# Moving the front's elementwise passes of a quantised feed-forward from VectorE to GpSimd

### What does this kernel compute?

```python
def _activation_quant(x):
    scale = 127.0 / jnp.clip(jnp.max(jnp.abs(x), axis=-1, keepdims=True), EPS_ACT)
    return jnp.clip(jnp.round(x * scale), -128, 127) / scale
...
def _bitlinear(x, w, b):
    xn = _layer_norm(x)
    xq = _activation_quant(xn)
    wq = _weight_quant(w)
    return jnp.einsum('bsd,fd->bsf', xq, wq) + b
...
h = _bitlinear(x, w1, b1)           # w1: 2048 x 512
h = jax.nn.gelu(h, approximate=False)
return _bitlinear(h, w2, b2)        # w2: 512 x 2048
...
x = x + _L0_ffn_ref(_layernorm(x, axis=-1), L0_ffn_w1, L0_ffn_b1, L0_ffn_w2, L0_ffn_b2)
```

### What was edited?

The five elementwise passes of the front (two normalisations, scale with rounding constant, subtraction of the constant into q1, diagonal matrix) become instructions of GpSimd. VectorE keeps the statistics, the maxima and the small scale values. New semaphores carry the results between the two. On VectorE `heads_back` now stands before `first_norm`, and GpSimd makes the diagonal matrix before q1. GpSimd's 16 turns are unrolled.

```diff
-    LINKS = 17
+    LINKS = 14
...
-        diag_ready = st.sem("diag_ready")
+        diag_ready, xn_again, xn_scaled, scale1_ready = (
+            st.sem(s) for s in ("diag_ready", "xn_again", "xn_scaled", "scale1_ready"))
...
-            for n in range(1, 5):
-                rstd(f_veps, f_rstd, n)
+            def first_apply(n, norm):
+                rstd(f_veps, f_rstd, norm)
+                pool.wait_ge(rstd_ready, norm)
+                if not (isinstance(n, int) and n == 0):
+                    pool.wait_ge(q1_ready, n)
+                pool.tensor_scalar(xn[:, :], x[:, :], f_mom[:, 0, 0:1], f_rstd[:, 0:1], ALU.subtract, ALU.mult).then_inc(x_used, 1)
+
+            def second_apply(n, norm):
+                rstd(f_veps, f_rstd, norm)
+                pool.wait_ge(rstd_ready, norm)
+                pool.tensor_scalar(xn[:, :], xn[:, :], f_mom[:, 0, 0:1], f_rstd[:, 0:1], ALU.subtract, ALU.mult).then_inc(xn_again, 1)
+
+            def round_front(n):
+                pool.wait_ge(scale1_ready, n + 1)
+                pool.tensor_scalar(xn[:, :], xn[:, :], scal1[:, 2:3], ROUND, ALU.mult, ALU.add).then_inc(xn_scaled, 1)
+                if not (isinstance(n, int) and n == 0):
+                    pool.wait_ge(h_done, n * HB)
+                pool.wait_ge(winv_ready, 1)
+                pool.tensor_scalar(diag[:, :], ident[:, :], scal1[:, 2:3], winv[:, 0:1], ALU.mult, ALU.mult).then_inc(diag_ready, 1)
+                pool.wait_ge(xn_scaled, n + 1)
+                pool.tensor_scalar(q1[:, :], xn[:, :], -ROUND, None, ALU.add).then_inc(q1_ready, 1)
+
+            for n in range(2):
+                first_apply(n, 2 * n + 1)
+                second_apply(n, 2 * n + 2)
+                round_front(n)
...
                 if left >= 2:
-                    rstd(f_veps, f_rstd, n + 2)
-                    rstd(f_veps, f_rstd, n + 3)
+                    first_apply(b + 2, n + 2)
+                    second_apply(b + 2, n + 3)
+                    round_front(b + 2)
...
-            over_batches(pool, batch)
+            for b in range(BATCHES):
+                batch(b, BATCHES - 1 - b)
...
-            def first_norm(n, norm):
-                dve.wait_ge(rstd_ready, norm)
-                ins = dve.tensor_scalar(xn[:, :], x[:, :], f_mom[:, 0, 0:1], f_rstd[:, 0:1], ALU.subtract, ALU.mult)
-                ins.then_inc(x_used, 1)
+            def first_norm(n):
                 dve.wait_ge(x_used, n + 1)
                 ch.link(dve.bn_stats(f_stats[:, 0, :], xn[:, :]))
                 norm_moments(f_stats[:, 0, :], f_mom[:, 0, :], f_veps)
 
-            def second_norm(norm):
-                dve.wait_ge(rstd_ready, norm)
-                ch.link(dve.tensor_scalar(xn[:, :], xn[:, :], f_mom[:, 0, 0:1], f_rstd[:, 0:1], ALU.subtract, ALU.mult))
+            def front_magnitude(n):
+                dve.wait_ge(xn_again, n + 1)
+                if not (isinstance(n, int) and n == 0):
+                    dve.wait_ge(diag_ready, n)
+                    dve.wait_ge(hscale_ready, n)
                 ch.link(dve.tensor_reduce(scal1[:, 0:1], xn[:, :], AX.X, ALU.max, apply_absolute_value=True))
-
-            def round_front(n=None):
-                ch.link(scales(scal1))
-                ch.link(dve.tensor_scalar(xn[:, :], xn[:, :], scal1[:, 2:3], ROUND, ALU.mult, ALU.add))
-                if n is not None:
-                    dve.wait_ge(h_done, n * HB)
-                dve.tensor_scalar(q1[:, :], xn[:, :], -ROUND, None, ALU.add).then_inc(q1_ready, 1)
-                dve.tensor_scalar(diag[:, :], ident[:, :], scal1[:, 2:3], winv[:, 0:1], ALU.mult, ALU.mult).then_inc(diag_ready, 1)
+                scales(scal1).then_inc(scale1_ready, 1)
...
                 back_shift(norm + 1)
-                if ahead:
-                    first_norm(b + 2, norm + 2)
                 if not first:
                     heads_back(b - 1)
+                if ahead:
+                    first_norm(b + 2)
                 back_magnitude(b)
                 if ahead:
-                    second_norm(norm + 3)
-                    round_front(b + 2)
+                    front_magnitude(b + 2)
                 back_round(b)
```

More of the change, by code:

```diff
@@ L1340, in _ @@
                 first_norm_statistics(n)
-                first_norm(n, 2 * n + 1)
-                second_norm(2 * n + 2)
-                round_front(n or None)
+                first_norm(n)
+                front_magnitude(n)
                 front_scale(n or None)
```

### Where does the old version spend its time?

How to read it: one execution, slowest core, us unless ns; L and a number is a source line. 1 busy time by engine, 2 the same in 40 slices (tenths; PEclk the granted TensorE clock), 3 DMA queues, 4 the chain that set the end, 5 groups by cost and what they waited for, 6 DMA issues and landing times. The chain is left out here.

```text
span 3414.3 us, 54436 instructions
## 1 busy us (share of the span) xinstructions
PE 3027.6 (89%) x17844; PEld 2191.3 (64%) x17844; DVE 2118.5 (62%) x4069; ACT 1737.3 (51%) x4719; POOL 1558.6 (46%) x1101
## 2 busy tenths in 40 slices
PE   8997999999999992786798898998997889869999
PEld 6775555556555551333677787787876777757777
DVE  5444777777777764887667667767675666542221
ACT  4444666667666664544445444444443777631111
POOL 2222555555555550111477677677787444400000
PEclk9998999999999996898999999999998999979999
DMA  2111000000000003111422322322322211131100
GB/s 87 47 52 41 7 25 12 25 12 25 12 25 12 12 13 130 40 48 48 143 83 83 131 72 99 115 87 84 112 87 77 88 51 52 35 141 37 37 25 13
DMA packets 76091, 198.33 MB, mean 58 GB/s; under 512 B 5792, under 2 KB 7328, under 8 KB 72736
## 3 DMA queue, kind: packets, MB, share of 16 engines
q1 hardware_dynamic: 75936, 196.27, 16.9%
HBM read 162.56 MB, written 33.69 MB: 57 GB/s over the span
## 5 line engine op out<-in xcount | busy, mean ns | idle before, releaser
L1689 POOL TENSOR_TENSOR sb_terms<-sb_terms 128x1040 f32<-128x1040 f32 (+2 forms) x160 | 616.7, 3854 | 260.7 <-DVE sb_terms L1772 253.1
L815 POOL TENSOR_TENSOR ma_probs<-ma_probs,ma_rsum 128x512 f32<-128x512 f32 x512 | 523.0, 1040 | 402.3 <-DVE ma_rsum L835 400.3
L829 DVE TENSOR_REDUCE ma_negmax<-ma_scores 128x1 f32<-128x512 f32 x512 | 342.9, 675 | 135.9 <-PE ma_scores L1024 135.3
L925 ACT ACTIVATE ma_probs<-ma_scores,ma_negmax 128x512 f32<-128x512 f32 x512 | 359.7, 703 | 46.9 <-DVE ma_negmax L829 46.8
L1772 DVE TENSOR_SCALAR sb_terms<-sb_idx,sb_table 128x520 f32<-128x520 int32 x512 | 357.0, 767 | 41.1 <-DMA sb_idx<-in_tm_indices 39.2
L1034 PE MATMUL ma_work<-ma_ident,ma_probs 128*128 128x128 f32 x2048 | 270.8, 275 | 23.7 <-POOL ma_probs L815 17.1
L1034 PEld LDWEIGHTS ma_work<-ma_ident,ma_probs 128*128 128x128 f32 x2048 | 233.7, 141 | 81.7 <-ACT ma_probsT L954 39.0
L1970 PE MATMUL sb_ring<-sb_xnT_high,sb_w_high 128*128 128x512 f32 x512 | 211.9, 414 | 27.0 <-DVE sb_w_low L1729 25.5
L1045 PE MATMUL ma_obank<-ma_probsT,ma_v 128*64 128x512 f32 x1024 | 233.8, 598 | 1.5 <-DVE ma_oT_low L854 1.5
L1970 PE MATMUL sb_ring<-sb_xnT_low,sb_w_high 128*128 128x512 f32 x512 | 206.7, 404 | 0.0
L1970 PE MATMUL sb_ring<-sb_xnT_high,sb_w_low 128*128 128x512 f32 x512 | 206.6, 403 | 0.0
(11 more groups left out here) (379 smaller groups left out, 7741.4 us busy)
## 6 DMA issues: line engine op xcount, KB each, us to landing
sb_w_raw<-in_sb_packs SPq DMA_DIRECT2D x66, 768.0 KB, 4.6
sb_wv_raw<-in_sb_w_quads SPq DMA_DIRECT2D x16, 1024.0 KB, 6.3
sb_idx<-in_tm_indices SPq DMA_DIRECT2D x32, 260.0 KB, 5.1
looked_up<-sb_found SPq DMA_DIRECT2D x32, 260.0 KB, 5.0
tm_row_low<-looked_up SPq DMA_DIRECT2D x5, 1040.0 KB, 12.2
sa_x<-in_x SPq DMA_DIRECT2D x4, 1024.0 KB, 9.3
sa_xres<-in_x SPq DMA_DIRECT2D x4, 1024.0 KB, 7.4
stream<-sa_y SPq DMA_DIRECT2D x4, 1024.0 KB, 5.1
```

Of the source, the lines that this page charges most:

```text
L815: pool.tensor_tensor(probs[:, r, :], probs[:, r, :], rsum[:, r:r + 1].broadcast_to([P, D]), ALU.mult).then_inc(probs_ready, 1)
L829: dve.tensor_reduce(negmax[:, u % KEPT:u % KEPT + 1], scores[u % RING][:, :], AX.X, ALU.max, negate=True).then_inc(negmax_ready, 1)
L925: act.activation(probs[:, r, :], scores[u % RING][:, :], ACT.Exp, bias=negmax[:, r:r + 1], accum_out=sums[:, r:r + 1]).then_inc(exps_ready, 1)
L1689: pool.tensor_tensor(out, left, right, ALU.add).then_inc(sums_made, 1)
```

### What were the times without the change?

| what | value |
|---|---|
| median of three runs | 3417.7 us |
| the profiled execution, time / span | 3416.05 us / 3414.3 us |
| busy over the whole span | TensorE 89%, VectorE 62%, ScalarE 51%, GpSimd 46% |
| VectorE busy from 1500 to 1540 us, in the stage | 34.32 of 40 us |
| TensorE / ScalarE / GpSimd busy in the same stretch | 34.41 / 16.57 / 6.76 us |
| start of the output's instruction (L1354) in two turns that follow each other | 1501.83 and 1518.20 us |
| ScalarE's pass that makes u (L1434), start and duration | 1508.47 us, 2.09 us |
| start of the maximum of u on VectorE (L1326) | 1510.98 us |

### What happened to the run time?

The kernel needs nearly the same time, 0.28% more.

With the change the kernel takes 3427.2 us (median of 8 runs, 3423.2 to 3430.4) against 3417.7 us on the same chips (8 runs, 3414.8 to 3420.4): ratio 1.0028, 95% interval 1.0017 to 1.0039. It is 9.5 us slower; 3408.7 us was forecast.

A forecast was written before the change was run, and what follows sets the result against it. VectorE's in-order list, about 14 us in a 16.4 us batch period, was taken to set the feed-forward pace. 14 batches x 0.75 = 10.5 us, less 1.5 us at the start, gives 9 us: 3408.7 us, range 3400 to 3420 us.

The forecast's parts named there:

- What leaves VectorE, and that not all of it comes back: Feed-forward stage: five VectorE passes, 2.35 us, leave each of 14 batches; waiting for ScalarE's rounding of u limits one part to 0.9 us.
- The cost of a GpSimd pass: Open term, 512 columns: 0.64 us gains about 1.2 us a batch, 1.27 us about 0.6; 0.75 us was taken.
- The start: Start of the feed-forward stage: 1.5 us lost, as nothing hides GpSimd's longer chain in the first front.
- TensorE's slack holds a later q1: Each batch: q1 comes about 1.2 us later, which TensorE's slack ahead of the next copy of q2T still holds.
- The other side: Slower way: GpSimd passes of about 2 us beside busy VectorE, period 16.7 us, start 5 us, about 3427 us; slower chance 0.15.
- Both of its waits: Slower way: x_used holds VectorE before the maximum of u; q1 holds TensorE until q2's transposes come late.
- two rows that were nearest in size: Profile rows used to price a GpSimd pass: single-input pass over 512 columns 0.64 us, the stage's two-input addition 1.27 us.

### Why was the prediction wrong?

The main cause of the loss of 9.5 us is the length of GpSimd's two normalising passes: 2.08 us each, where VectorE took 0.55, and VectorE waits for the first of them in every turn and for both at the start. With only the operation of these two passes replaced by a multiplication and an addition (0.69 us, the subtraction of the mean left out) the kernel took 3412.0 us, ratio 0.9986 (0.9976 to 0.9995) to the kernel before: from 0.28% slower to 0.14% faster, with the order of the instructions, the semaphores and the unrolled turns of the change.

- **What leaves VectorE, and that not all of it comes back: right.** VectorE's busy time from 1400 to 1580 us fell from 154.5 to 130.5 us. Behind the maximum of u the forecast was that VectorE would get there before ScalarE and win 0.9 us; its gap there went from 0.92 to 0.04 us.
- **The cost of a GpSimd pass: the step that failed.** The forecast took 0.64 to 1.27 us for 512 columns, from a select and a two-input addition. Those rows had the size but not the operation. Subtract-then-multiply takes 2.08 us; multiply-then-add takes 0.69 with one per-row operand and 0.77 with two. So ahead of the maximum of u the turn did not win 0.4 or lose 0.2 us, as forecast: it lost 0.9 (the maximum starts 9.29 us after the last output's end in place of 8.41), which is all that was won behind it. With the rounding half (scaling, q1, diagonal matrix) alone put back on VectorE, VectorE still waited 1.76 us a turn for the first normalisation and the kernel took 3429.7 us.
- **What the forecast put at nothing.** At 0.64 us a pass it had a gain of 1.2 us a turn. With normalising passes of 0.69 us a turn gained 0.64 us (15.79 in place of 16.43) and the kernel 4.6 us (3412.0 against 3416.5), half of the 9 us forecast. Beside GpSimd's passes VectorE's rounding of q2 took 1.71 us in place of 1.29, for which the forecast had no term, and the start still lost 2.4 us to the first store. So the price of the pass was not the only thing that was off.
- **The start: the right place, the wrong size.** 1.5 us were forecast for the start, where nothing hides the longer chain; it lost 7.6 us to the first store. Two passes of 2.08 us, one of 0.69, the diagonal matrix of 0.46 and q1 of 1.50 stand there one behind the other, and ScalarE's rounding of the second weights, which comes behind the copy of the transposed q1, started 5.0 us later. With the first two fronts computed as before 5.2 us came back, and with the two normalising passes shortened to 0.69 us 5.2 us as well.
- **TensorE's slack holds a later q1: wrong.** q1 was to come 1.2 us later, which TensorE was to absorb; it came 3.2 us later against the output, because the diagonal matrix, now ahead of it on GpSimd, takes 1.46 us beside VectorE's rounding of q2 where it takes 0.46 while VectorE is idle, and q1 itself 1.50. TensorE stood idle for 2.5 to 4.8 us, its bias product took 3.65 us in some turns (granted clock 1.00) and 5.0 to 6.47 in others (0.56 in the longest), and in the latter q2's transposes came late. With the normalisations alone put back on VectorE this was what held most turns at 16.7 us, and the kernel took 3423.1 us; with the diagonal matrix put back as well the wait went, and it took 3416.6 us, the same as before the change. This cause is second: with the whole change it made two of twelve turns 17.15 us long, where the others took 16.38 to 16.61. Either half of the move alone costs time (6.5 us with only the rounding half on GpSimd, 13.2 us with only the normalisations), and the two losses do not add up to that of both (9.5 us): VectorE's waits cover each other, and with the normalisations alone it has the rounding half's passes to do as well.
- **The other side was named.** The prediction's way to a slower kernel, passes of about 2 us, a turn of 16.7 us and 5 us at the start, ending at 3427 us, is what happened: 2.08, 16.58, 7.6 and 3427.2 us. Both of its waits were seen. Its reason, a busy VectorE, was not the right one: in the first front the pass took 2.09 us with VectorE idle. That the total agrees to the microsecond is luck, since the start lost more and the turns less than it had. It got a chance of 0.15, as the forecast went by two rows that were nearest in size.

Not settled: why GpSimd's subtraction is slow. One run showed that it goes with the operation, not with the number of per-row operands, and that was not taken further. The 1.65 us that the stage lost in its last turns were not followed up either.

### What carries over to other kernels?

Before a pass moves to another engine, look for a row of the same operation there, not of the same size; where there is none, price the slow case in full, since here a factor of three between two forms of one instruction decided the sign. Write a normalisation on GpSimd as a multiplication and an addition (scale and shift per row), which took 0.77 us where subtraction and multiplication took 2.08. The shift has to be made first; for the back's normalisation this kernel does it with two VectorE instructions of about 0.15 us, and no run here tried it in the front. And where the moved pass is a link between two instructions of the crowded engine, with nothing of that engine's in between, its whole length counts, not the time that it frees: the first normalisation cost its length, the second ran beside the maximum of u and cost 0.2 us of waiting.

### What did the runs show of the hardware?

- On GpSimd, 128x512 float32 with VectorE idle or in statistics: multiply-add 0.69 us (0.77 with two per-row operands), subtract-multiply 2.00 to 2.09, a single addition of a constant into bfloat16 1.50, the same as multiply by 1.0 and add 0.62. The GPSIMD Engine Reference of the Trainium skill (section 4.1, Engine selection) calls one-input elementwise work there "roughly line-rate". The first and last of these are 1.4 times VectorE's 0.49 and 0.43 us; the single addition is 3.5 times VectorE's 0.43 and the subtraction nearly four times its 0.55, and there the measurement decides.
- VectorE's constant additions from float32 to bfloat16 (q2) and GpSimd's passes hold each other up. GpSimd's diagonal matrix takes 0.46 us alone; started 0.09 us into q2's rounding it took 1.46 and ended 0.25 us after it. Where GpSimd was there first, with the shorter passes, q2's rounding took 1.71 us in place of 1.29. The Trainium skill's SBUF — State Buffer (Who interferes with whom) says that, with VectorE in a two-port mode, whichever of the two issues first gets a shared port pair for the whole instruction and the other fully blocks. The diagonal matrix's row agrees; the rows with the shorter passes agree only in kind, as q1's pass (2.05 us, 1.50 alone) and the two instructions of q2's rounding overlapped and both came out longer.
- TensorE's eight bias products of a batch, always of the same shapes, took 3.65 us or 5.0 to 6.47 us after idle times of 2.5 to 4.8 us. The mean granted clock was 1.00 (2.4 GHz) where they took 3.65 us, 0.68 in a stretch of 5.35 us and 0.56 in the one of 6.47 us. With the same idle time of 3.34 us both 3.65 and 5.35 us occurred, so that a turn's length can't be read from its idle time alone.
